# A graph kernel with its tables made a step ahead, one clearing a lot, later list work, and one unread product a group on TensorE

## What was changed

- The messages of group n are multiplied at the end of step n, after the units, and no longer in step n + 1.
- The tables of units (`picks`) are made one step ahead and have three buffers for two.
- The rows to clear in a lot are written by one DMA from 32 partitions, with longer pieces; the least fill of lot 3 is 224 for 240. Lots 1 to 4 are cleared at steps 2, 12, 16 and 20 for 2, 3, 4 and 5.
- The lists are turned to floats after the first normalization, and two of the four transposed lists wait until steps 2 to 5.
- VectorE makes four of the last lot's seven tables of units, GpSimd three.
- From group 56 on TensorE does one product of 512 columns, `identb` by `near_g` into `ps_mt`, ahead of the spreading; nobody reads it, and the spreading overwrites its first 64 partitions.

```diff
-LOTS = ((1, 114, 2, 100), (5, 120, 8, 672), (4, 112, 7, 528), (2, 112, 4, 240), (1, 114, 2, 100))
+LOTS = ((1, 114, 2, 100), (5, 120, 8, 672), (4, 112, 7, 528), (2, 112, 4, 224), (1, 114, 2, 100))
-PICKS = 2
+PICKS = 3
+CLEARERS = 32
...
             def clear_lot(q):
-                for r0, r1 in CLEARS[q]:
-                    sp.dma_start(places(q, r0, r1), zeros[0:r1 - r0, :, :]).then_inc(cleared[q], 16)
+                sp.dma_start(spare_places(q), zeros[0:CLEARERS, 0:CLEAR_ROWS[q] * ROW]
+                             .rearrange("p (a c) -> p a c", a=1).to_broadcast([CLEARERS, NBLK, CLEAR_ROWS[q] * ROW])) \
+                  .then_inc(cleared[q], 16)
 
             clear_lot(0)
+            CLEAR_STEPS = (2, 12, 16, 20)
...
-                if n in range(2, 2 + LAST):
-                    clear_lot(n - 1)
+                if n in CLEAR_STEPS:
+                    clear_lot(1 + CLEAR_STEPS.index(n))
...
-            for u in range(FIRST_OF[LAST], len(UNITS)):
+            for u in range(FIRST_OF[LAST] + 1, len(UNITS), 2):
                 q, c, some = UNITS[u]
...
+            def spread_near(n):
+
+                g = ORDER[n]
+                pe.matmul(ps_mt[0:WINDOW, 0, :], identb[0:G, g:g + 1].to_broadcast([G, WINDOW]), near_g[:, :],
+                          start=True, stop=True).then_inc(near_spread, 1)
+
...
             for n in range(STEPS):
-                if n < G:
-                    g = ORDER[n]
-                    if n >= 1:
-                        pe.wait_ge(here_done, n)
-                    pe.matmul(ps_mt[0:WINDOW, 0, :], identb[0:G, g:g + 1].to_broadcast([G, WINDOW]), near_g[:, :],
-                              start=True, stop=True).then_inc(near_spread, 1)
-                if 1 <= n <= G:
-                    b, s = (n - 1) % 2, (n - 1) % SLOTS
+                if 1 <= n < G:
                     pe.wait_ge(here_done, n)
-                    pe.wait_ge(win_loaded[s], ((n - 1) // SLOTS + 1) * 16)
-                    if n >= 3:
-                        pe.wait_ge(msg_ready, n - 2)
-                    for j in range(LANES):
-                        mm = pe.matmul(ps_b[:, b, j, :], here[:, b, j, :], hwin[:, s, :], start=True, stop=True)
-                    mm.then_inc(msg_summed, 1)
+                    if n >= SPANS[1][0]:
+                        pe.matmul(ps_mt[:, 0, :], identb[0:G, :], near_g[:, :], start=True, stop=True)
+                    spread_near(n)
...
                 for u in units_at(n):
                     sum_unit(u)
+                if n < G:
+                    b, s = n % 2, n % SLOTS
+                    pe.wait_ge(here_done, n + 1)
+                    pe.wait_ge(win_loaded[s], (n // SLOTS + 1) * 16)
+                    if n >= 2:
+                        pe.wait_ge(msg_ready, n - 1)
+                    for j in range(LANES):
+                        mm = pe.matmul(ps_b[:, b, j, :], here[:, b, j, :], hwin[:, s, :], start=True, stop=True)
+                    mm.then_inc(msg_summed, 1)
...
-                for u in units_at(n):
+                for u in units_at(n + 1):
                     pick_unit(u)
...
+            pick_unit(FIRST_OF[LAST])
             for c, ch in enumerate(CHUNKS):
+                if c % 2 == 0 and c + 2 < NCH:
+                    pick_unit(FIRST_OF[LAST] + c + 2)
                 add_side(LAST, c)
```

More of the change, by code:

```diff
@@ L98, in lot_of @@
         return next(q for q in range(len(LOTS)) if n < LOT_END[q])
[L100 to L105, removed]
+    CLEAR_ROWS = [(LOT_ROOM[q] - LOT_LEAST[q]) // CLEARERS for q in range(len(LOTS))]
+    assert all(LOT_LEAST[q] + CLEARERS * CLEAR_ROWS[q] == LOT_ROOM[q] for q in range(len(LOTS)))
+    ZEROS = max(CLEAR_ROWS) * ROW
     UNITS = [(q, c, ch[i:i + RING_ROWS // LOT_ROWS[q]]) for q in range(len(LOTS)) for c, ch in enumerate(CHUNKS)
@@ L138, in padded_blocks, with spare_places @@
         return bass.AP(t.tensor, a0 * NP_ * D, [[D, P], [NP_ * D, a1 - a0], [1, D]])
-    def places(q, r0, r1):
-        return bass.AP(sorted_table.tensor, (LOT_AT[q] + r0) * ROW,
-                       [[ROW, r1 - r0], [LOT_ROOM[q] * ROW, NBLK], [1, ROW]])
+    def spare_places(q):
+        return bass.AP(sorted_table.tensor, (LOT_AT[q] + LOT_LEAST[q]) * ROW,
+                       [[CLEAR_ROWS[q] * ROW, CLEARERS], [LOT_ROOM[q] * ROW, NBLK], [1, CLEAR_ROWS[q] * ROW]])
     def sorted_rows(q, chunk):
@@ L255, in gnn_kernel @@
         ends = sb("ends", [1, 2, GROUP], I32)
-        zeros = m[:, :, :, :].rearrange("p s j c -> p (s j c)")[:, 0:NBLK * ROW].rearrange("p (a c) -> p a c", c=ROW)
+        zeros = m[:, :, :, :].rearrange("p s j c -> p (s j c)")[:, 0:ZEROS]
         gathered = msg[:, 0:LANDING, :, 0:D]
@@ L492, in _ @@
             sp.wait_ge(zeroed, 1)
-            sp.dma_start(h_table[N:N + WINDOW, :], zeros[0:WINDOW, 0, 0:D]).then_inc(pad_cleared, 16)
+            sp.dma_start(h_table[N:N + WINDOW, :], zeros[0:WINDOW, 0:D]).then_inc(pad_cleared, 16)
             def clear_lot(q):
-                for r0, r1 in CLEARS[q]:
-                    sp.dma_start(places(q, r0, r1), zeros[0:r1 - r0, :, :]).then_inc(cleared[q], 16)
+                sp.dma_start(spare_places(q), zeros[0:CLEARERS, 0:CLEAR_ROWS[q] * ROW]
+                             .rearrange("p (a c) -> p a c", a=1).to_broadcast([CLEARERS, NBLK, CLEAR_ROWS[q] * ROW])) \
+                  .then_inc(cleared[q], 16)
             clear_lot(0)
+            CLEAR_STEPS = (2, 12, 16, 20)
             for c, ch in enumerate(CHUNKS):
@@ L518, in load_unit @@
                         sp.wait_ge(scattered[s], 16 * LANES * len(range(s, LOT_END[q], SLOTS)))
-                    sp.wait_ge(cleared[q], 16 * len(CLEARS[q]))
+                    sp.wait_ge(cleared[q], 16)
                 if u >= RING:
@@ L671, in _ @@
                 if n == 0 or lot_of(n) != lot_of(n - 1):
-                    pool.wait_ge(cleared[lot_of(n)], 16 * len(CLEARS[lot_of(n)]))
+                    pool.wait_ge(cleared[lot_of(n)], 16)
                 for j in range(LANES):
@@ L885, in _, with turn_list @@
             pe.transpose(ps_cap[0:1, 1, 0:G], dst_f[:, 0:1], ident[0:G, 0:G]).then_inc(base_turned, 1)
[L886 to L889, removed]
+            def turn_list(t, bank):
                 for j in range(LANES):
@@ L926, in sum_unit @@
                 k = q * NCH + c
+                if u == 0:
+                    pe.wait_ge(lists_ready, 4)
                 if k >= 2 and some[0] == CHUNKS[c][0]:
@@ L929, in sum_unit @@
                 pe.wait_ge(ring_loaded[u % RING], 16 * (u // RING + 1))
-                if q < LAST:
-                    pe.wait_ge(picked, u + 1)
+                after = u - FIRST_OF[LAST]
+                if after > 0 and after % 2 == 1:
+                    pe.wait_ge(last_picked, (after + 1) // 2)
                 else:
-                    pe.wait_ge(last_picked, u - FIRST_OF[LAST] + 1)
+                    pe.wait_ge(picked, u + 1 - max(after, 0) // 2)
                 for i, a in enumerate(some):
@@ L939, in sum_unit @@
                 mm.then_inc(unit_summed, 1)
-            pe.wait_ge(blocks_told, 3)
-            pe.wait_ge(marks_made, 5 + 2 * BATCH)
-            pe.wait_ge(lists_ready, 4)
+            def spread_near(n):
+                g = ORDER[n]
+                pe.matmul(ps_mt[0:WINDOW, 0, :], identb[0:G, g:g + 1].to_broadcast([G, WINDOW]), near_g[:, :],
+                          start=True, stop=True).then_inc(near_spread, 1)
+            pe.wait_ge(near_done, 1)
+            spread_near(0)
+            pe.wait_ge(marks_made, 5 + 2 * BATCH)
@@ L944, in _ @@
+            pe.wait_ge(blocks_told, 3)
+            spread_blocks(0)
+            pe.wait_ge(lists_loaded, 16 * 9)
+            turn_list(w_g, ps_sum[:, 0, :])
+            pe.wait_ge(low_done, 1)
+            turn_list(low_f, ps_sum[:, 1, :])
             pe.wait_ge(base_ready, 1)
-            spread_blocks(0)
             sum_base(0)
             sum_places(0)
-            pe.wait_ge(near_done, 1)
             for n in range(STEPS):
-                if n < G:
-                    g = ORDER[n]
-                    if n >= 1:
-                        pe.wait_ge(here_done, n)
-                    pe.matmul(ps_mt[0:WINDOW, 0, :], identb[0:G, g:g + 1].to_broadcast([G, WINDOW]), near_g[:, :],
-                              start=True, stop=True).then_inc(near_spread, 1)
-                if 1 <= n <= G:
-                    b, s = (n - 1) % 2, (n - 1) % SLOTS
-                    pe.wait_ge(here_done, n)
-                    pe.wait_ge(win_loaded[s], ((n - 1) // SLOTS + 1) * 16)
-                    if n >= 3:
-                        pe.wait_ge(msg_ready, n - 2)
-                    for j in range(LANES):
-                        mm = pe.matmul(ps_b[:, b, j, :], here[:, b, j, :], hwin[:, s, :], start=True, stop=True)
-                    mm.then_inc(msg_summed, 1)
@@ new lines, in _ @@
+                if 1 <= n < G:
+                    pe.wait_ge(here_done, n)
+                    if n >= SPANS[1][0]:
```

(68 more changed lines are left out.)

## The program it belongs to

```python
h = relu(layernorm(x))
side = segment_sum(edge_weight[:, None] * h[dst], src, 3125)   # rows = src, cols = dst
x = x + (h + 3 * side) / 4
h = relu(layernorm(x))
m = h[src] + edge_attr
ex = exp(m - segment_max(m, dst)[dst])
agg = segment_sum(m * ex / segment_sum(ex, dst)[dst], dst, 3125)
x = x + relu(agg @ mlp_w.T + mlp_b) * scale + h
```

## Where the time went without the edit

| | before |
|---|---|
| timed runs | 1304.12, 1312.31, 1313.41 us; median 1312.31 |
| profiled execution, its span | 1310.91 us, 1309.2 us |
| busy PE, DVE, ACT, POOL | 979.6, 728.4, 565.1, 858.9 us |
| granted clock 45 to 130, 220 to 320, 450 to 580, 640 to 690 us | 1.00, 0.50, 0.58, 0.86 |
| granted clock 720 to 1309 us | 0.94 |
| scatters L674 on POOL, 416 | busy 409.5 us; idle before them 245.5 us, of it 129.4 after ACT L759 |
| idle of POOL after ACT L759, 130 to 440 us | 16.4 us |
| sums L937 on PE | busy 220.5 us; idle before them 108.3 us, of it 95.9 after DVE L1245 |
| chain that ended last | POOL 36%, PE 34%, issue 18%, DVE 7% |

### Its profile

How to read it: one execution, slowest core, us unless ns; L and a number is a source line. 1 busy time by engine, 2 the same in 40 slices (tenths; PEclk the granted TensorE clock), 3 DMA queues, 4 the chain that set the end, 5 groups by cost and what they waited for, 6 DMA issues and landing times.

```text
span 1309.2 us, 19334 instructions
## 1 busy us (share of the span) xinstructions
PE 979.6 (75%) x5311; PEld 807.4 (62%) x5311; DVE 728.4 (56%) x1105; ACT 565.1 (43%) x1760; POOL 858.9 (66%) x928
## 2 busy tenths in 40 slices
PE   2447789974778778887887367787877777877986
PEld 1335677753667667676777346666666666666765
DVE  7225335422333333433355467878787777878884
ACT  3113123322111111211110467777777777778774
POOL 5438767777776454574454677777777777777751
PEclk9999655555665665666698689999999999999897
DMA  7972421212534342333375233333333333334311
GB/s 191 234 175 88 141 91 61 65 62 81 148 107 125 84 102 82 99 118 104 119 197 168 61 85 105 105 108 100 108 100 108 102 108 100 108 101 108 99 49 51
DMA packets 104996, 142.49 MB, mean 109 GB/s; under 512 B 18999, under 2 KB 69325, under 8 KB 104929
## 3 DMA queue, kind: packets, MB, share of 16 engines
q1 hardware_dynamic: 77489, 85.57, 25.1%
q0 software_dynamic: 26624, 55.43, 14.5%
q10 hardware_dynamic: 816, 0.70, 0.2%
HBM read 95.38 MB, written 46.25 MB: 108 GB/s over the span
## 4 chain that ended last, share of the span: by engine, by line
POOL 36%; PE 34%; issue 18%; DVE 7%; ACT 2%; DMA 1%; ACTq 0%; SPq 0%; DVEq 0%; POOLq 0%
POOL msg L695 29%; PE ps_sum L937 15%; PE ps_b L963 10%; POOL sorted_table L674 5%; DVE bank L1245 4%; PE ps_mt L954 3%; PE ps_cap L918 3%; POOL bank L685 2%; DVE ps_cap L1208 1%; PE ps_cap L898 1%; ACT hs L723 1%; PE ps_cap L908 1%; PE ps_sum L1024 0%; DMA ring<-sorted_table 0%; DMA msg<-h_table,rows 0%
## 5 line engine op out<-in xcount | busy, mean ns | idle before, releaser
L674 POOL DMA_INDIRECT sorted_table<-msg,place_t x416 | 409.5, 984 | 245.5 <-ACT msg L759 129.4
L695 POOL DMA_INDIRECT msg<-h_table,rows x416 | 397.5, 956 | 137.8 <-issue 126.5
L759 ACT ACTIVATE msg<-ps_b,w_t 128x128 f32<-128x128 f32 x416 | 118.8, 368 | 452.6 <-PE ps_b L963 452.6
L937 PE MATMUL ps_sum<-ring,bank 112*125 112x128 f32 (+2 forms) x1150 | 220.5, 371 | 108.3 <-DVE bank L1245 95.9
L937 PEld LDWEIGHTS ps_sum<-ring,bank 112*125 112x125 f32 (+2 forms) x1150 | 206.8, 278 | 119.5 <-issue 114.3
L1024 PEld LDWEIGHTS ps_sum<-bank 128*128 128x128 f32 x1664 | 207.1, 196 | 55.2 <-issue 50.9
L963 PE MATMUL ps_b<-hwin,bank 64*128 64x128 f32 x832 | 191.6, 399 | 53.6 <-issue 36.7
L963 PEld LDWEIGHTS ps_b<-hwin,bank 64*128 64x128 f32 x832 | 164.1, 291 | 94.9 <-issue 90.4
L1024 PE MATMUL ps_sum<-bank 128*128 128x64 f32 x1664 | 201.6, 275 | 2.1 <-DVE bank L1383 2.1
L1272 DVE TENSOR_SCALAR bank<-ps_mt,part_col 64x512 f32<-64x512 f32 x104 | 76.8, 739 | 210.7 <-PE ps_mt L954 210.6
L1376 DVE TENSOR_TENSOR_SCAN bank<-ps_cap,bank 128x511 f32<-128x511 f32 x104 | 133.2, 1281 | 3.7
(11 more groups left out here) (153 smaller groups left out, 1007.1 us busy)
## 6 DMA issues: line engine op xcount, KB each, us to landing
m<-in_edge_attr_dram SPq DMA_DIRECT2D x103, 256.0 KB
ring<-sorted_table SPq DMA_DIRECT2D x25, 495.0 KB
ring<-sorted_table SPq DMA_DIRECT2D x25, 404.2 KB
sorted_table<-msg,place_t POOLq DMA_INDIRECT x416, 2.5
msg<-h_table,rows POOLq DMA_INDIRECT x416
sorted_table<-m SPq DMA_DIRECT2D x4, 1650.0 KB, 13.2
ring<-sorted_table SPq DMA_DIRECT2D x12, 470.2 KB
ring<-sorted_table SPq DMA_DIRECT2D x12, 462.0 KB
```

The source lines that it names most:

```text
L674: nc.gpsimd.indirect_dma_start(sorted_table[:, :], bass.IndirectOffsetOnAxis(ap=place_t[:, n, j:j + 1], axis=0), msg[:, s, j, :], None).th ...
L695: nc.gpsimd.indirect_dma_start(gathered[:, g % LANDING, j, :], None, h2_table[:, :], bass.IndirectOffsetOnAxis(ap=rows[:, g, j:j + 1], axi ...
L759: copied = nc.scalar.activation(msg[:, s, j, 0:D], ps_b[:, b, j, :], ACT.Copy, scale=w_t[:, g, j:j + 1])
L937: mm = pe.matmul(ps_sum[0:NP_, k % 2, at:at + D], picks[0:of, t, i * wide + r, :], ring[0:of, u % RING, i * wide + r, 0:D], start=(r == 0) ...
```

## A guess before measuring

GpSimd's scatters were taken to set the first stage's least length, delayed by messages waiting for TensorE and its picks; gathers bound the second. Terms 25 + 42 + 18 = 85 us gave 1227 us, range 1188 to 1262 us.

## Measured

Change in run time: -9.7%.

| | before | after |
|---|---|---|
| timed runs, median | 1312.86 us | 1183.62 us |
| profiled execution, its span | 1310.91 us, 1309.2 us | 1181.11 us, 1179.4 us |
| ratio to before | | 0.903, 95% interval 0.897 to 0.908 |
| first scatter starts | 36.9 us | 32.3 us |
| last scatter starts | 677.6 us | 572.5 us |

Ratios and intervals leave out runs of the kernel before that fell in a slower state of the chip, so they can differ a little from the quotient of the medians. The last three lines of the table say where the profile's 129.8 us lie. The first scatter comes 4.6 us earlier, the run of scatters is 100.5 us shorter (640.7 us before, 540.2 us after), the way from the last scatter to the first gather 25.5 us shorter (67.5 against 42.0 us), and the rest takes 564.1 and 564.9 us.

A forecast was written before the change was run, and what follows sets the result against it.

The forecast's parts named there:

- The bound: First stage, about 735 us: GpSimd's scatters set its least length, about 4.9 us a group, but groups came every 6.3 us.
- the term for those waits: First stage: picks a step ahead in three buffers win 42 us of GpSimd's 72.7 us and 16 us of the middle.
- 26 us for the unread products: First stage: 48 unread products of 0.537 us each cost TensorE 26 us at the slow clock.
- 1195 us if the unread products lifted the clock to 2.4 GHz: First stage: with that clock the scatters alone bound the stage, and the time is near 1195 us.
- The early term: Start of the first stage: moved clearings take away about 10.80 and 10.90 us, later list work perhaps 3 us; 25 us together.
- The hole of step 2: Start of the first stage: the hole that the clearing at step 2 leaves before the windows; it was to stay.
- The end: End of the first stage: sharing the last lot's picks gives 13 us, fourth lot's sums without pick waits 5 us.
- The second stage: The part after the first stage, bound by gathers; it was to stay as it is.
- The way to the slower side: TensorE stays at 1.2 GHz, products and longer sums precede messages, late clearings hold up scatters: 1330 us; slower by over 1%: 0.02.

## Looking back

### Why the prediction was wrong

The forecast was 1227 us, in 1188 to 1262 us; measured were 1183.62 us against 1312.86. The main cause of the gain is that VectorE makes the tables of units one step ahead of TensorE's sums. With that edit alone on the kernel before (and a third buffer for the tables), the time was 1209.93 us, 103.7 of the 129 us.

- **The bound was named rightly.** The forecast said that the scatters of GpSimd set the least length of the first stage, at about 4.9 us a group, that the groups came every 6.3 us since the messages came late, and that the messages waited for TensorE, which waited for tables. Measured after: 5.0 us a group, and waits for messages of 1.8 us after 130 us instead of 89.1 us. The 6.3 us were read for the wrong stretch: they are the mean of the whole stage (409.5 us busy and 245.5 us idle for 104 groups); from 440 to 690 us, of which the forecast spoke, it was 7.0 us (131.5 and 108.1 us for 137 scatters).
- **The step that failed is the size of the term for those waits.** Of 72.7 and 16 us of waiting the forecast counted 42 us as won. The waits after 130 us fell by 87.3 us, and with the tables a step ahead alone the last scatter started 81.6 us earlier. The forecast kept back half, because it charged 26 us for the unread products and left TensorE at 1.2 GHz. Neither held it back. The products took 21.5 us of TensorE (48 of 0.449 us), but in time that TensorE had: with them taken out the kernel took 1182.03 us.
- **The clock was tied to the wrong part.** The forecast had 1195 us if the unread products lifted the clock to 2.4 GHz. The clock did rise, from 0.61 to 0.81 between 320 and 450 us, but not by them: without them it was 0.75 there and 0.86 from 450 to 550 us, and the kernel before with them alone had 0.66 and took 1314.78 us. What went with the rise is the tables made ahead: with these alone and no product the clock was 0.79, TensorE busy 128.5 of 130 us, and with the changed kernel's tables made in their own step again it fell to 0.58. So one edit gave the wait itself and then sums and messages at the faster level (eight message records took 1.16 us where they took 2.07); how much of the gain is the clock's no run tells.
- **Why the clock rose is argued, not shown.** The Trainium skill, page "TensorE: Matmul & The Clock Gate", section "A second HAM failure mode: psum-queue depth-cycling", tells of a kernel whose TensorE idles briefly between groups of products and so swings between the two levels. This trace agrees in part. Before, from 330 to 540 us, stops of mostly 1.5 to 3.3 us before the sums of a unit went with a clock of 0.50 to 0.67 in 19 of 21 stretches of 10 us; after, the clock was 0.8 or more in 13 of 18 such stretches with units to sum. But stops are not all of it: from 190 to 250 us of the kernel before, where there was nothing to sum, TensorE was busy 60.00 of 60 us at 0.50, and with the tables ahead alone it was busy 10.00 of 10 us at 0.58 from 390 to 400 us.
- **The early term came out, though not by both of its parts.** 25 us were forecast, 22 of them for the moved clearings and 3 for an earlier start. Clearings put back to steps 3 to 5 cost 23.2 us. The first scatter starts 4.6 us earlier, but that shows as no gain of its own: with the clearings put back the last scatter started at 596.6 us, and at 596.0 us in the kernel before with the tables ahead alone, whose first came 4.6 us later. The hole of step 2 stayed, as said: it is 6.94 us in the chain after.
- **The end was larger, and for another reason.** 18 us were forecast between the last scatter and the second stage, 13 of them for sharing the last lot's tables between VectorE and GpSimd and 5 for sums that no longer wait; 25.5 us were measured. With all seven tables still on GpSimd, tables a step ahead alone had already shortened it by 20.9 us, so 4.6 us at most are left for the sharing.
- **The second stage stayed**, as said: 564.1 and 564.9 us.
- **The way to the slower side** counted on TensorE at 1.2 GHz, longer waits before each message and late clearings in the way: 1330 us. One half of it is real, but only where the tables are not ahead. The changed kernel with tables in their own step took 1350.53 us, 8.9 us from message to message in the step looked at, because messages at the end of a step wait for the 0/1 table of the window, the unit's table and the sums. The late clearings held up nothing that shows: from 60 us on GpSimd waited 2.4 us in all for messages.

A better sum was at hand from the rows of before. GpSimd needs 5.0 us a group, and where the stops of the engine that feeds it can be taken away, its whole wait is the first guess. Here that is 129.4 us, less 13.3 us before the first scatter, about 9 us for the hole of step 2, and some 10 us since each of the 35 scatters that waited would then show a gap of 0.30 us: about 97 us, where the run of scatters became 100.5 us shorter. A deduction from it needs proof that the feeder exceeds 5.0 us a group even without stops. TensorE at 1.2 GHz did (an estimate from the rows: about 7 us in the third and second lots, 2.07 for messages, 0.64 for spreading, 3.75 for sums and a share of the places), but at 2.4 GHz the first three took 1.16, 0.40 and 1.99 us. So the forecast hung on the clock, and the rows of before left open to which side it would fall.

### What to carry to other kernels

When TensorE waits in every step for a table that another engine makes from data already there, make the table one step ahead; read from the trace at which pace the engine behind TensorE is bound, and take its whole wait, less the gaps that will show in its place, as the first guess of the gain. Padding TensorE with unread products was no substitute for taking away its stops: alone it gave 0.66 for 0.61 of the clock and no time. An order in which the critical output comes last in the step needs care: where the sums ahead of it waited for a table made in the same step, the changed kernel took 1350.53 us, more than the 1312.86 us before the change.

### What the runs showed that was not expected

- One index is worth 167 us: the changed kernel took 1183.62 us with VectorE making the tables of step n + 1 in step n, and 1350.53 us with those of step n, all else equal.
- 48 products of 512 columns, 21.5 us of TensorE's busy time on an engine 96% busy in that stretch (124.93 of 130 us), cost nothing measurable (1183.62 against 1182.03 us). GpSimd set the pace there, at 98.62 us busy of 130: an engine can be nearly always busy and still not be the bound.
- The one clearing DMA of 3300 KB took 22.2 us to land, and the windows of 32 KB took 9.2 us in the median from 40 to 130 us, where they took 2.4 us before; yet from 60 to 130 us GpSimd waited only 0.6 us for messages.
- A higher clock alone gave no time: one execution of the changed kernel with tables in their own step had a mean clock of 0.845 and took 1355.61 us, the three others 0.766 to 0.778 and 1348.26 to 1351.34 us.
